# Turning h for the router and the shared expert: on TensorE, or by transfers between partitions and VectorE

**Profiler page.** The page is one execution under the profiler, slowest core; times in us unless marked ns, Lnnn a source line. Parts: engine busy times, 40 slices in busy tenths (PEclk is TensorE's granted clock), DMA queues, the critical chain, the costliest instruction groups (busy, mean ns, idle before and its releaser), DMA issues.

```text
span 1079.5 us, 15991 instructions
## 1 busy us (share of the span) xinstructions
PE 1068.7 (99%) x4938; PEld 881.8 (82%) x4939; DVE 618.2 (57%) x650; ACT 476.3 (44%) x569; POOL 285.0 (26%) x325
## 2 busy tenths in 40 slices
PE   8999999999999999999999999999999999999998
PEld 7888888888888888888888887878888888888887
DVE  6655555436675668686866767345562545534454
ACT  6656565533222467665755755333222322222310
POOL 1000000000005666556655660221003110032040
PEclk9999999999999999999999999999999999999999
DMA  9766665632245778998897876473466435563355
GB/s 350 298 251 251 235 241 189 223 145 79 78 195 205 262 264 277 354 320 299 306 359 263 299 247 240 163 291 131 82 246 242 170 117 140 231 233 136 117 184 206
DMA packets 46389, 240.66 MB, mean 223 GB/s; under 512 B 6354, under 2 KB 12626, under 8 KB 36434
## 3 DMA queue, kind: packets, MB, share of 16 engines
q1 hardware_dynamic: 20434, 154.15, 39.3%
q0 software_dynamic: 19008, 62.41, 16.8%
q10 hardware_dynamic: 6912, 23.66, 5.7%
HBM read 200.87 MB, written 43.52 MB: 226 GB/s over the span
## 4 chain that ended last, share of the span: by engine, by line
PE 97%; DMA 1%; issue 1%; ACT 1%; DVE 0%; ACTq 0%; SPq 0%; DVEq 0%
PE bank L526 31%; PE bank L528 31%; PE bank L527 31%; PE bank L547 1%; PE bank L539 1%; PE bank L733 1%; DMA raw<-cond_w 1%; ACT w_split_sb L804 0%; DVE w_split_sb L1067 0%; PE bank L667 0%; PE bank L556 0%; DMA ids<-ids 0%; ACT y_out L804 0%; PE bank L654 0%; PE bank L699 0%
## 5 line engine op out<-in xcount | busy, mean ns | idle before, releaser
L1067 DVE TENSOR_TENSOR w_split_sb<-raw,w_split_sb 128x2048 fp32r<-128x2048 f32 (+3 forms) x152 | 258.7, 1724 | 86.4 <-ACT w_split_sb L804 86.1
L804 ACT ACTIVATE w_split_sb<-raw 128x2048 fp32r<-128x2048 f32 (+3 forms) x152 | 218.3, 1461 | 72.1 <-PE bank L528 53.8
L465 POOL DMA_INDIRECT h_in<-h_dram,idx_h x156 | 186.2, 1193 | 114.4 <-DVE tile_f L1351 68.1
L526 PE MATMUL bank<-hT_hi,w_split_sb 128*128 128x512 f32 x512 | 199.8, 390 | 0.6 <-DVE w_split_sb L1067 0.6
L528 PE MATMUL bank<-hT_hi,w_split_sb 128*128 128x512 f32 x512 | 199.2, 389 | 0.0
L527 PE MATMUL bank<-hT_lo,w_split_sb 128*128 128x512 f32 x512 | 199.2, 389 | 0.0
L526 PE MATMUL bank<-w_split_sb,tile_hT 128*128 (+1 forms) x312 | 124.8, 400 | 1.4 <-issue 1.4
L528 PE MATMUL bank<-w_split_sb,tile_hT 128*128 (+1 forms) x312 | 122.0, 391 | 0.0
L527 PE MATMUL bank<-w_split_sb,tile_hT 128*128 (+1 forms) x312 | 121.7, 390 | 0.0
L526 PEld LDWEIGHTS bank<-hT_hi,w_split_sb 128*128 128x128 f32 x512 | 96.1, 188 | 20.7 <-issue 0.9
L528 PEld LDWEIGHTS bank<-hT_hi,w_split_sb 128*128 128x128 f32 x512 | 96.1, 188 | 20.2
(11 more groups left out here) (152 smaller groups left out, 1466.0 us busy)
## 6 DMA issues: line engine op xcount, KB each, us to landing
raw<-sh_gu_w SPq DMA_DIRECT2D x16, 2048.0 KB, 9.0
raw<-exp_gu_w SPq DMA_DIRECT2D x16, 2048.0 KB
raw<-cond_w SPq DMA_DIRECT2D x14, 2048.0 KB, 8.5
y_dram<-y_out ACTq DMA_DIRECT2D x39, 512.0 KB, 4.1
raw<-sh_down_w SPq DMA_DIRECT2D x8, 2048.0 KB, 7.7
raw<-exp_down_w SPq DMA_DIRECT2D x16, 1024.0 KB, 9.2
h_dram<-h_blk POOLq DMA_DIRECT2D x16, 512.0 KB, 6.3
x_raw_sb<-xT SPq DMA_DIRECT2D x7, 1024.0 KB, 9.5
```

Of the source, the lines that this page charges most:

```text
L465: nc.gpsimd.indirect_dma_start(out=h_in[par][:, i, :], out_offset=None, in_=h_blocks, in_offset=bass.IndirectOffsetOnAxis(ap=idx_h[par][:, ...
L526: nc.tensor.matmul(dst, lhs[0], rhs[0], start=first, stop=False)
L804: return nc.scalar.activation(dst, src, ACT.Copy)
L1067: return nc.vector.tensor_tensor(dst, src, hi.bitcast(F32), ALU.subtract)
```

**Old kernel.**

| what | value |
|---|---|
| time, median of 3 (lowest to highest) | 1081.92 us (1081.18 to 1082.76) |
| the profiled execution's own time | 1081.02 us |
| its span in the trace | 1079.5 us |
| PE busy | 1068.7 us (99% of the span) |
| DVE (VectorE) busy | 618.2 us (57%) |
| ACT (ScalarE) busy | 476.3 us (44%) |
| POOL (GpSimd) busy | 285.0 us (26%) |
| chain of work that ended last | PE 97% |
| granted TensorE clock | 1.00 |

**Task.**

```python
x:  (8, 256, 1024) f32          # 8 batches of 256 tokens, 2048 tokens in all
h = einsum("bsi,boi->bso", x, cond_weight[ids])            # one 1024 x 1024 matrix per batch
shared = (silu(h @ sh_gate.T) * (h @ sh_up.T)) @ sh_down.T  # inner width 1024
logits = h @ gate_w.T                                       # 16 experts
vals, idx = top_k(softmax(logits), 2); vals = vals / sum(vals)
moe = sum over the two experts of vals * down(silu(gate(h)) * up(h))   # inner width 256
out = x + moe + shared
```

**Modification.** For seven of the eight batches TensorE no longer transposes h. When a batch is in `h_blk` (of which there are now two), the sync engine issues 16 transfers (32 partitions, two rows of 1 KB each) that bring the column blocks of `h_blk` to other partitions, into a new tile `c_blk`, and VectorE transposes the 32x32 blocks of that into `q_f32`, from which ScalarE and VectorE make `hT_hi` and `hT_lo`. The copy to `h_row` falls away for these batches. The sync engine issues the transfers between the two weight transfers of a later batch. The router's matmuls move from after unit 1 to after unit 5 of the next quarter. The last batch, which the shared expert needs first, goes over TensorE as before. Both halves of a weight chunk are now split at the first unit of a pair. The core of the diff:

```diff
-    h_blk = at("h_blk", [P, 2, BLOCKS, KT, 32], F32, 192)
+    h_blk = [at(f"h_blk{i}", [P, 2, BLOCKS, KT, 32], F32, kb) for i, kb in enumerate((104, 192))]
+    c_blk = at("c_blk", [P, 2, BLOCKS, HID // BLOCKS], F32, 112)
...
-        h_store = [sem(f"h_store{i}") for i in range(2)]
+        h_store = [[sem(f"h_store{b2}{m}") for m in range(2)] for b2 in range(2)]
         hT_in = [sem(f"hT_in{j}") for j in range(BLOCKS)]
+        moved = sem("moved")
...
+        LAST_Q = QUARTERS - 1
+        MOVED = BATCHES - 1
+        B_PARTS = 2
+        MOVE_DMAS = BLOCKS * BLOCKS
+
+        def turned_unit(u):
+
+            return u - UPQ // 2
...
+            def move(b, slot):
+
+                sp.wait_ge(hb_ev, 4 * b + 4 + 2)
+                sp.sem_inc(passed, 1)
+                sp.wait_ge(hT_turned, B_PARTS * b + B_PARTS)
+                sp.sem_inc(passed, 1)
+                for i in range(BLOCKS):
+                    for j in range(BLOCKS):
+                        sp.dma_start(c_blk[32 * j:32 * (j + 1), :, i, :],
+                                     h_blk[slot][32 * i:32 * (i + 1), :, j, :, :].rearrange("t m k c -> t m (k c)")).then_inc(moved, 16)
...
                         chunk(4 * q + 2 * b2 + n, n, cond_w[bass.ds(a, 1), n, :, :].rearrange("o p n -> (o p) n"))
+                        if n == 0 and not first:
+                            move(2 * q - 2 + b2, b2)
...
-            def transpose_unit(q, u):
+            def transpose_unit(u):
                 m = u % 2
-                pe.wait_ge(h_ev, UPQ * q + u + 3)
-                pe.wait_ge(t_lo, UPQ * q + u + 1)
+                pe.wait_ge(h_ev, turned_unit(u) + 3)
+                pe.wait_ge(t_lo, turned_unit(u) + 1)
                 for i in range(4):
                     last = nc.tensor.transpose(bank[4 + m][:, i * P:(i + 1) * P], h_row[:, m, i * P:(i + 1) * P], ident[:, :])
                 last.then_inc(t_mm, 1)
 
             def router(q):
 
-                pe.wait_ge(t_lo, UPQ * q + UPQ + 2)
+                if isinstance(q, int) and q == LAST_Q:
+                    pe.wait_ge(hT_split, B_PARTS * MOVED)
+                    pe.wait_ge(t_lo, turned_unit(UPQ) + 2)
+                else:
+                    pe.wait_ge(hT_split, 2 * B_PARTS * (q + 1))
...
-                            if u == 1 and not first:
+                            if u == 5 and not first:
                                 router(q - 1)
-                            if u:
-                                transpose_unit(q, u - 1)
-                            elif not first:
-                                transpose_unit(q - 1, UPQ - 1)
-                            if u == 3 and not first:
+                            if ends and u > UPQ // 2:
+                                transpose_unit(u - 1)
+                            if u == 7 and not first:
                                 transpose_logits(q - 1)
...
+            pe.wait_ge(hT_split, B_PARTS * MOVED - 1)
+            pe.wait_ge(t_lo, turned_unit(UPQ - 2) + 2)
             first_inner(0, 0)
-            transpose_unit(QUARTERS - 1, UPQ - 1)
+            transpose_unit(UPQ - 1)
             first_inner(1, 0)
-            pe.wait_ge(t_lo, UPQ * QUARTERS + 2)
+            pe.wait_ge(hT_split, B_PARTS * MOVED)
+            pe.wait_ge(t_lo, turned_unit(UPQ) + 2)
...
-            def cond_quarter(q, first=False, second=False, last=False):
+            def batch_hi(b, b2):
+
+                for h in range(B_PARTS):
+                    act.wait_ge(hT_turned, B_PARTS * b + B_PARTS + h + 1)
+                    t0 = SEQ * b2
+                    copy(hT[0][:, 4 * h:4 * h + 4, t0:t0 + SEQ], q_f32[:, 4 * h:4 * h + 4, t0:t0 + SEQ]).then_inc(hT_hi, 1)
+
+            def cond_quarter(q, first=False, last=False):
                 for u in range(UPQ):
                     b2, n, m = u // 4, u // 2 % 2, u % 2
-                    if m == 0:
-                        c = 4 * q + 2 * b2 + n + 1
-
                     if first and u == 0:
                         w_hi_second()
-                    elif not (first and u == 1):
-                        w_hi_half(c, (n + 1) % 2, m, (h_mm, 2 * c, 16 * (2 * q + b2 + (1 if n == 0 else 2))))
-                    if n == 0 and m == (first and u < 2) and not (last and b2 == 1):
+                    elif m == 0:
+                        c = 4 * q + 2 * b2 + n + 1
+                        for hf in range(2):
+                            w_hi_half(c, (n + 1) % 2, hf, (h_mm, 2 * c, 16 * (2 * q + b2 + (1 if n == 0 else 2))))
+                    if n == 0 and m == 1 and not (last and b2 == 1):
 
                         act.wait_ge(h_mm, UPQ * q + 4 * b2 + 2)
                         x_hi_part(2 * q + b2 + 1, 1 - b2)
+                    if u == 6 and last:
+                        batch_hi(2 * q, 0)
                     act.wait_ge(h_mm, UPQ * q + u + 3)
-                    act.wait_ge(t_mm, UPQ * q + u + 1)
-                    copy(h_row[:, m, :], bank[m][:, :]).then_inc(h_ev, 1)
-                    if n == 0 and (not first or b2):
-                        act.wait_ge(h_store[m], 16 * (2 * q + b2))
-                    copy(h_blk[:, m, :, 4 * n:4 * n + 4, :].rearrange("p j k c -> p k j c"),
+                    if last and b2:
+                        act.wait_ge(x_split, BATCHES + 1)
+                        act.wait_ge(t_mm, turned_unit(u) + 1)
+                        copy(h_row[:, m, :], bank[m][:, :]).then_inc(h_ev, 1)
+                    if n == 0 and not first:
+                        act.wait_ge(h_store[b2][m], 16 * q)
+                        act.wait_ge(hT_turned, B_PARTS * (2 * q + b2))
+                    copy(h_blk[b2][:, m, :, 4 * n:4 * n + 4, :].rearrange("p j k c -> p k j c"),
                          bank[m][:, :].rearrange("p (k j c) -> p k j c", k=4, j=BLOCKS)).then_inc(hb_ev, 1)
-                    if u:
-                        unit_hi(q, u - 1, first)
-                    elif not first:
-                        unit_hi(q - 1, UPQ - 1, second)
+                    if u == 3 and not first:
+                        batch_hi(2 * q - 1, 1)
+                    if u == 7 and not last:
+                        batch_hi(2 * q, 0)
+                    if last and u > UPQ // 2:
+                        unit_hi(u - 1)
...
+            def batch_turn(b, b2):
+
+                dve.wait_ge(moved, 16 * MOVE_DMAS * (b + 1))
+                for h in range(B_PARTS):
+                    nc.vector.transpose(q_f32[:, 4 * h:4 * h + 4, SEQ * b2:SEQ * (b2 + 1)].rearrange("p k (i t) -> p i k t", t=32),
+                                        c_blk[:, :, :, 128 * h:128 * (h + 1)].rearrange("p m i (k c) -> p (m i) k c", c=32)).then_inc(hT_turned, 1)
+
+            def batch_lo(b, b2):
+                t0 = SEQ * b2
+                for h in range(B_PARTS):
+                    dve.wait_ge(hT_hi, B_PARTS * b + h + 1)
+                    lo(hT[1][:, 4 * h:4 * h + 4, t0:t0 + SEQ], q_f32[:, 4 * h:4 * h + 4, t0:t0 + SEQ],
+                       hT[0][:, 4 * h:4 * h + 4, t0:t0 + SEQ]).then_inc(hT_split, 1)
 
             def cond_quarter(q, first=False, last=False):
                 for u in range(UPQ):
@@ -1124,23 +1181,30 @@
                             a, b = i * CH // 4, (i + 1) * CH // 4
                             ins = lo(w_split_sb[:, 1, 1, a:b], raw[1][:, a:b], w_split_sb[:, 1, 0, a:b])
                         ins.then_inc(w_split, 1)
-                    elif not (first and u == 1):
-                        w_lo_half(4 * q + 2 * b2 + n + 1, (n + 1) % 2, m)
-                    if n == 0 and m == (first and u < 2) and not (last and b2 == 1):
+                    elif m == 0:
+                        for hf in range(2):
+                            w_lo_half(4 * q + 2 * b2 + n + 1, (n + 1) % 2, hf)
+                    if n == 0 and m == 1 and not (last and b2 == 1):
                         x_lo_part(2 * q + b2 + 1, 1 - b2)
-                    if u == 1 and not first:
-                        logits_T_out(q - 1)
-                    if u:
-                        unit_lo(q, u - 1)
-                    elif not first:
-                        unit_lo(q - 1, UPQ - 1)
+                    if last and u > UPQ // 2:
+                        unit_lo(u - 1)
+                    if u == 2 and not first:
+                        batch_turn(2 * q - 1, 1)
                     if u == 3 and not first:
+                        batch_lo(2 * q - 1, 1)
+                    if u == (5 if last else 6):
+                        if not first:
+                            logits_T_out(q - 1)
+                        batch_turn(2 * q, 0)
+                    if u == (6 if last else 7):
+                        batch_lo(2 * q, 0)
+                    if u == 7 and not first:
                         logits_out(q - 1)
```

(96 more changed lines are left out.)

**Effect.** The edit saved 1.2% of the run time.

The changed kernel takes 1068.15 us (median of 4, 1067.69 to 1069.79) where the kernel before takes 1081.55 us (1081.17 to 1082.76): 13.4 us less, ratio 0.9877 with a 95% interval of 0.9863 to 0.9892. The profiled execution after is one of 1069.79 us, with a span of 1068.2 us.

A forecast was written before the change was run, and what follows sets the result against it. TensorE, busy for all of 145 us in the first stage, was taken as the bound. Removing 28 x 0.46 = 12.9 us of transposes, with added work beside the path, gave nearly the whole gain: 1069.5 us, within 1067.0 to 1076.0.

The forecast's parts named there:

- TensorE's time for the transposes: First stage, between units: four transposes cost 0.46 us a unit, 28 of 32 units lose them, 12.9 us, all on the path.
- The stages behind: Stages after the first: also bounded by TensorE, so they just start earlier.
- Work added to VectorE: First stage: two transposes of 1.2 us a batch, VectorE gaining less than 3 us a batch while idle 45% of it.
- one unit or so of slack: Router matmuls, placed four units later: they would have about one unit to spare.
- The work taken off ScalarE: First stage: ScalarE, busy 85 of 145 us, loses a copy per unit; no separate gain was forecast for it.
- The sync engine's queue: Per batch: 16 issues of about 0.35 us, 5.6 us; landing may take 10 us, against some two units of 5.9 us.
- The way to the slower side: Weight transfers held up behind the 16 issues: TensorE waits about 3 us in seven batches, about 1090 us; slower 0.08.
- The bytes: Transfers in the first stage: the move adds 1 MB a batch in 1 KB pieces, some 45 GB/s beside 235.

**Why the prediction was right.**

It forecast 1069.5 us, within 1067.0 to 1076.0, from 1081.92 us; 1068.15 us was measured, against 1081.55 us before: a gain of 13.4 us, with 12.4 forecast.

**The main cause is TensorE's time for the transposes.** The prediction read 0.46 us for four transposes out of one unit of the first stage and took 28 units' worth, 12.9 us, off the total, because TensorE was busy without a gap there. When 28 times four transposes of a constant tile were given back to TensorE, which nothing waits for, and everything else was left as changed, the kernel took 1081.56 us, the time of the kernel before; without them the same kernel took 1068.63 us. The difference is 12.9 us. Read over a whole unit (5.92 us before, 5.44 us after) the price is 0.48 us and the sum 13.4 us; the 0.02 us lie in matmuls further behind the transposes. The stages behind only start earlier, as forecast: 140 us with 706 matmuls begin at 217 us before and at 205 us after. The record of one such transpose lasts 0.27 us, and four of them one by one would be 1.09 us, so the 28 units would have come to 30 us: the right price was the distance between the matmuls on either side, not the length of the records.

The Trainium skill (TensorE: Matmul & The Clock Gate, Part 4: PE-mode transpose) gives about 275 ns for a 128x128 bf16 transpose in one kernel. The records here, f32, last 270 to 273 ns, which agrees, but among matmuls the chip gave back only 0.12 us for each.

**Work added to VectorE cost nothing.** The forecast was less than 3 us more a batch. VectorE's busy time in 145 us of the first stage rose by 17.4 us (80.10 to 97.46), under 3 us for each of the six or so batches in it, and it had stood idle for 65 us. A transpose of 128x1024 in 32x32 blocks took 1.21 us, and VectorE never waited for a block to arrive. The router, which the prediction gave one unit or so of slack, started 6.7 us after the `hT` that it needs was complete, a little over a unit.

The Trainium skill (VectorE: DVE Perf Modes, The three transpose paths) says that VectorE transposes 32x32 blocks independently of one another, and not a whole 128x128 tile. No run here tried a whole tile.

In this kernel 16 transfers a batch bring the blocks to their partitions, and they are the dear part: 11.1 to 13.1 us of the queue, against 2.4 us of VectorE.

**The work taken off ScalarE earned nothing.** With the 28 copies of 0.6 us put back, ScalarE was busy 90.49 us instead of 78.88 us of the stretch, and the kernel took 1069.43 us against 1068.63 us, inside the spread of those runs.

**The sync engine's queue was mis-sized, and that it cost nothing was in part luck.** The prediction took 0.35 us an issue and 10 us to landing from transfers of 512 KB out of HBM: 15.6 us for a batch's 16, against some two units of 5.9 us, 11.8 us, until VectorE asks for the blocks. By these figures VectorE would have waited some 4 us a batch, and the prediction does not say what that would cost. Measured, an issue of 64 KB from SBUF to SBUF took 0.60 us, some up to 2.5 us, so that a batch's 16 held the queue for 11.1 to 13.1 us and not 5.6; such a transfer landed after 2.6 us; a batch's last block was there 12.5 to 14.6 us after the first issue; and VectorE came for it after 16.0 to 17.5 us, about three units. Three terms were off and made up for one another.

The queue that was thought to be a quarter full is half full, and each second weight transfer now starts when the last issue lets it. It landed after 7.6 to 7.8 us, and ScalarE asked for it 10.1 to 14.9 us after its issue, so at least 2.3 us were to spare. The weight transfer after it, issued 3.8 to 6.4 us later, took 8.8 to 15.2 us to land, where weights took 7.4 to 8.9 before the change; in one batch ScalarE began to split it 0.1 us after it had landed. The held-back transfer, that of x and the next move's transfers were under way in that time; which of them slowed it was not separated. The prediction has no such term: it looked only at the weights behind a move.

**The way to the slower side was real, and one step off.** The prediction named it: issues that hold up the weights, about 1090 us. With the same bytes in twice as many issues the kernel took 1091.73 us, slower than the kernel before at 1081.21 us on the same chip. A move then held the queue for 21.3 us, about as long as TensorE takes for a batch; ScalarE waited 32.6 us for weights and VectorE 30.3 us for the blocks. TensorE itself waited 17.3 us, for banks that ScalarE had not emptied and for `hT`, and not for weights as forecast; some 4 us more, an estimate, went with its clock, which fell to the lower level (granted clock 0.51 and 0.57 in two stretches of 7 and 8 us) at waits of 6.0, 3.9 and 3.6 us. The bytes were not at fault, which had not changed. In the changed kernel itself TensorE waits for nothing in this stage but the first weights.

**The bytes** were forecast at 45 GB/s on top of 235, 280 in all; 301 was measured. The moves were rightly priced: 92 of their transfers fall into the 145 us, 6.0 MB or 42 GB/s. The other 24 GB/s come mostly from the shorter stage, of which the same 145 us hold more (12 weight transfers and 12 stores of h, where it was 11 and 10).

**What to carry to other kernels.**

Where one engine is busy without a gap, work that moves from it to idle engines is worth the distance between its neighbours' starts, here 0.46 to 0.48 us for four transposes of 0.27 us, times the count; put the work alone back to prove it. Look up the price of an issue from a transfer of the same kind (SBUF to SBUF here, not HBM to SBUF), and count issues rather than bytes: in the queue that also loads the weights, 16 issues a batch cost nothing that shows, and 32 half as big turned a gain of 13 us into a loss of 10. The slack of a transfer is the time from its issue to the moment the next engine asks, less its time to landing; read it for every transfer that the change moves, since here it ran from 0.1 us to over 7.

**What the runs showed of the hardware that was not expected.**

- Issuing a transfer from SBUF to SBUF took 0.597 us on the sync engine's queue (median), one from HBM to SBUF 0.33 to 0.36 us for 2 MB of weights and 0.348 us (median) for 512 KB of h; 32 rows of 1 KB took as long to issue (0.591 us) as 64. So neither bytes nor rows set the price here; whether the source or the shape of the transfer does was not tried.
- Such a transfer of 64 KB landed in 2.6 us (median; 2.0 at the least, 9.4 at the most). The medians of the seven moves run from 2.1 to 6.6 us; the two longest, 6.2 and 6.6 us, are those of the moves that were issued while a weight transfer of 14.5 or 15.2 us was under way.
- In the profiled execution after, TensorE had waited 3.0 us for the first weights, and the granted clock of the stretch from 10 to 15 us was 0.74, with matmuls of up to 628 ns at the lower level (1.2 GHz) where 389 ns is usual at 2.4 GHz. The profiled execution before shows 1.00 in that stretch. This execution, 1069.79 us, was the longest of its four; the stretch lies ahead of all that the change touches, apart from the order of the first splits. The run with the copies back on ScalarE shows the same: a wait of 3.1 us, then 0.72 in that stretch. What sets the clock off was not tried.
